# Turning the experts' outputs one step later, directly ahead of the next input's transposes

## The chip, the cores and the metric

One Trainium2 chip, one of its cores. The metric is the device time of one execution in microseconds (us); lower is better. Engines are named as in the profile: PE (TensorE matmul), PEld (its weight loads), DVE (VectorE), ACT (ScalarE), POOL (GpSimd), SP (SyncE, here only a DMA queue). L12 is line 12 of the kernel.

## What is computed

`reference()` is a "macaron" block on x of 16 x 256 tokens with 128 channels:

```python
x = x + 0.5 * ffn(layernorm(x))      # phase 0 of the experts
x = x + attention(layernorm(x))
x = x + 0.5 * ffn(layernorm(x))      # phase 1 of the experts
# ffn: route each token to 2 of 8 experts (hyperbolic distance to centroids), then
h = gelu(x @ W1[e] + b1[e])          # 128 -> 512, exact gelu
y = h @ W2[e] + b2[e]                # 512 -> 128
out = sum over the 2 experts of weight * y
```

The attention has 16 heads of 64, a causal mask and a low-rank key/value path.

## The kernel before, in words

**Phases.** Routing, experts 0 (`moe(0)`), attention, routing of the second pass (most of it inside the attention), experts 1 (`moe(1)`), final additions and the store of the result. Every engine runs its own hand-written program; semaphores join them. Nothing plans the order at run time: an engine does what stands next in its program, and a wait holds up all that stands behind it.

**Experts.** The 8192 (token, expert) pairs stand in DRAM lists sorted by expert, in 23 blocks of 512 rows (`BLOCKS`), each block of one expert. A block has four steps (`FC` = 4, c = 0 to 3), one for each 128 of the 512 hidden features, so a phase has 92 steps; s is the step, n = s // 4 the block. In step s:

- PE runs `layer1(s)` (three float32r matmuls of 512 columns, L664 to L666: high and low parts of input and weight), then `layer2_hi(s-2)` (two, L675 and L676) and `layer2_lo(s-3)` (one, L683).
- ACT runs `gelu(s)` (L928) and, for even s, the copy to the high part (L933). DVE runs for odd s the copy to the high part (L1443), and for every s the low part (L1447).

Once a block, around those steps:

- **Input.** `turn_block(n+1)`: PE turns the next block's 512 rows by four float32 transposes (L652) into bank `xT_bank`, behind `layer1` of step c = 1. ACT copies the high part (L921), DVE subtracts the low part (`block_lo`, L1435), and `layer1` of the next block's first step waits for that.
- **Output.** ACT adds the bias at c = 3 of block n+1 (`output`, L939, sets `y_done`). PE turns the result back by four transposes (`turn_output`, L691) into `yT_bank`, which waits for `y_done` and for DVE to have emptied the bank of the block before (`yout_done`). DVE multiplies by the routing weight (`output`, L1466, sets `yout_done`). POOL writes the 512 rows to DRAM with four indirect DMAs (`store_output`, L500). DVE's `weigh` (L1456 to L1459) at c = 2 works out rows and weights.

Before the change, `turn_output(n-2)` stands at c = 0 of block n on PE, and `output(n-2)` at c = 0 on DVE.

**Around a phase.** SP loads weights and inputs ahead (L395, L403) and, at two fixed places in a phase and after it, reads finished rows back (`fetch`, L387) once their stores have landed; DVE adds them to x (`add_back`, L1507 and L1509) at c = 3 of blocks 15 and 19 of a phase. In phase 0 DVE and PE also prepare the first attention sequence (L1515 to L1547, L704, L695) from block 16 on. POOL's program goes straight from the last `store_output` of phase 0 to the attention: its first work there (L542) divides the first softmax, and PE turns those (L815) before anything else of that head. After phase 1, the last `fetch` waits for the last store, DVE adds, and SP stores the result.

The change touches the PE program `moe` (L728 to L751) and the DVE program `moe` (L1469 on). ACT's, POOL's and SP's programs stay as they are.

Of the kernel before, what the change touches and what calls it, by code (L numbers as in the profile page):

```python
# [18 lines left out]
def macaron_block(nc, x, w_down, wq, wuk, wuv, w_out, centroids, wp_t, wp, bp, w, bias, out):  # L19
# [3 lines left out]
    FC = w.shape[2] // (2 * P)  # L23
# [11 lines left out]
    BLOCKS = (TOP * TOKENS - E) // BLOCK + E  # L35
# [16 lines left out]
    with ctx:  # L52
# [521 lines left out]
        def _(pe):  # L574
# [72 lines left out]
            def turn_block(n):  # L647
                pe.wait_ge(xg_loaded[n % XR], 16 * (n // XR + 1))
                if n > 0:
                    pe.wait_ge(xb_lo_done, n)  # L650
                for q in range(BQ):
                    last = T.transpose(xT_bank[:, q * P:(q + 1) * P], xg[n % XR][:, q, 0:D], ident[:])  # L652
                last.then_inc(xb_mm, 1)

            def layer1(s):
                n, c = s // FC, s % FC
                if c == 0:
                    pe.wait_ge(xb_lo_done, n + 1)
                    pe.wait_ge(w_loaded[n % WR], 16 * (n // WR + 1))
                if s >= 3:  # L660
                    pe.wait_ge(gelu_done, s - 2)
                ws, dst = wring[n % WR], h_bank[s % 3]
                w_hi, w_lo = ws[:, c * P:(c + 1) * P], ws[:, WCOLS + c * P:WCOLS + (c + 1) * P]
                T.matmul(dst, w_hi, xb_hi[n % 2], start=True, stop=False)  # L664
                T.matmul(dst, w_hi, xb_lo[n % 2], start=False, stop=False)  # L665
                T.matmul(dst, w_lo, xb_hi[n % 2], start=False, stop=True).then_inc(l1_done, 1)  # L666

            def layer2_hi(s):
                n, c = s // FC, s % FC
                pe.wait_ge(h_hi_done[s % 2], s // 2 + 1)  # L670
                if c == 0 and n >= 2:
                    pe.wait_ge(y_done, n - 1)
                ws = wring[n % WR]
                at = HALF + c * P
                T.matmul(y_bank[n % 2], ws[:, at:at + P], h_hi[s % HR], start=c == 0, stop=False)  # L675
                T.matmul(y_bank[n % 2], ws[:, WCOLS + at:WCOLS + at + P], h_hi[s % HR], start=False, stop=False) \  # L676
                    .then_inc(l2_hi_done, 1)

            def layer2_lo(s):
                n, c = s // FC, s % FC  # L680
                pe.wait_ge(h_lo_done, s + 1)
                at = HALF + c * P
                T.matmul(y_bank[n % 2], wring[n % WR][:, at:at + P], h_lo[s % HR], start=False, stop=c == FC - 1) \  # L683
                    .then_inc(l2_lo_done, 1)

            def turn_output(n):
                pe.wait_ge(y_done, n + 1)
                if n > 0:
                    pe.wait_ge(yout_done, n)
                for q in range(BQ):  # L690
                    last = T.transpose(yT_bank[:, q * P:(q + 1) * P], y_sb[n % 2][:, q * P:(q + 1) * P], ident[:])  # L691
                last.then_inc(yT_mm, 1)
# [6 lines left out]
            def turn_tokens(b):  # L699
                pe.wait_ge(norm_done, b + 1)  # L700
                if b > 0:
                    pe.wait_ge(v_done[1], QT * b)
                for t in range(QT):
                    last = T.transpose(aux_bank[:, t * P:(t + 1) * P], xn[:, t, :], ident[:])  # L704
                last.then_inc(x_mm, 1)

            def latents(b):
                pe.wait_ge(x_lo_done, b + 1)
                three_passes(aux_bank[:, 0:SEQ], [m[:] for m in wd_hl], x_hl[b % 2]).then_inc(lat_mm, 1)

            def values(b, half, t):

                if half == 0 and t == 0:
                    pe.wait_ge(lat_lo_done, b + 1)

                    if b > 1:
                        pe.wait_ge(dot_2, b - 1)
                else:
                    if half == 1 and t == 0:
                        counted = sum(group_slot(g) + COUNT2_AT < PAIRS * b - 1 for g in range(LAST_GROUP))  # L720
                        if counted > 0:
                            pe.wait_ge(taken_2, counted)
                    n = half * QT + t - 1
                    pe.wait_ge(v_done[n // QT], QT * b + n % QT + 1)
                three_passes(aux_bank, [m[:, t * P:(t + 1) * P] for m in lat_hl[b % 2]],
                             [m[:, half * HALF:(half + 1) * HALF] for m in wuv_hl]).then_inc(v_mm, 1)

            def moe(f):  # L728
                s0, s1 = f * STEPS, (f + 1) * STEPS
                turn_block(f * BLOCKS)  # L730
                for s in range(s0, s1 + FC + 1):
                    n, c = s // FC, s % FC
                    if s < s1:
                        layer1(s)
                    if c == 0 and n - 2 >= f * BLOCKS:
                        turn_output(n - 2)
                    if c == 1 and n + 1 < (f + 1) * BLOCKS:
                        turn_block(n + 1)

                    if f == 0 and c == 3:  # L740
                        if n == FIRST_LN + 1:
                            turn_tokens(0)
                        if n == FIRST_LN + 2:
                            pe.wait_ge(att_lo, len(att_hl) + 1)
                            latents(0)
                        if n in (FIRST_LN + 3, FIRST_LN + 4):
                            values(0, 0, n - FIRST_LN - 3)
                    if s0 <= s - 2 < s1:
                        layer2_hi(s - 2)
                    if s0 <= s - 3 < s1:  # L750
                        layer2_lo(s - 3)  # L751
# [99 lines left out]

            routing()
            moe(0)
            for i in SLOTS:
                attention_slot(i)
            moe(1)


# [206 lines left out]
        def _(dve):  # L1065
# [367 lines left out]
            def block_lo(n):  # L1433
                dve.wait_ge(xb_hi_done, n + 1)
                V.tensor_tensor(xb_lo[n % 2], xT_bank, xb_hi[n % 2].bitcast(F32), ALU.subtract).then_inc(xb_lo_done, 1)  # L1435

            def split_h(s):
                k = s % HR
                if s % 2 == 1:
                    dve.wait_ge(gelu_done, s + 1)  # L1440
                    if s >= HR:
                        dve.wait_ge(l2_hi_done, s - HR + 1)
                    V.tensor_copy(h_hi[k], h_f[k]).then_inc(h_hi_done[1], 1)  # L1443
                if s >= HR:
                    dve.wait_ge(l2_lo_done, s - HR + 1)
                dve.wait_ge(h_hi_done[s % 2], s // 2 + 1)
                V.tensor_tensor(h_lo[k], h_f[k], h_hi[k].bitcast(F32), ALU.subtract).then_inc(h_lo_done, 1)  # L1447
# [21 lines left out]
            def moe(f):  # L1469
                s0, s1 = f * STEPS, (f + 1) * STEPS  # L1470
                block_lo(f * BLOCKS)
                for s in range(s0, s1 + FC + 1):
                    n, c = s // FC, s % FC
                    if s < s1:
                        split_h(s)
                        if c == 1 and n + 1 < (f + 1) * BLOCKS:
                            block_lo(n + 1)
                        if c == 2:
                            weigh(f, n)
                    if c == 0 and n - 2 >= f * BLOCKS:  # L1480
                        output(n - 2)
                    if c == 3 and n - f * BLOCKS in ADD_AT[0:2]:
                        add_back(f, ADD_AT.index(n - f * BLOCKS))

                    if f == 0 and n == FIRST_LN and c == 2:
                        dve.wait_ge(back_done, 1)
                        ln_stats(0)
                    if f == 0 and c == 1:
                        if n == FIRST_LN + 1:
                            ln_apply(0)  # L1490
                        if n == FIRST_LN + 2:
                            x_lo(0)
                        if n == FIRST_LN + 3:
                            lat_lo(0)
                        if n in (FIRST_LN + 4, FIRST_LN + 5):
                            values_0(0, n - FIRST_LN - 4)
# [35 lines left out]
            def x_lo(b):  # L1532
                dve.wait_ge(x_hi_done, b + 1)
                hi, lo = x_hl[b % 2]
                V.tensor_tensor(lo, aux_bank[:, 0:SEQ], hi.bitcast(F32), ALU.subtract).then_inc(x_lo_done, 1)
# [163 lines left out]
```

## Time and profile before

| | |
|---|---|
| median of 3 runs | 1146.92 us (1146.75 to 1147.99) |
| the profiled execution's own time | 1146.57 us |
| its span, first to last instruction | 1144.8 us |
| PE busy | 934.9 us, 82% of the span |
| DVE, ACT, POOL busy | 805.6, 681.6, 571.3 us |

The profiled execution lasts 1.77 us longer than its span and is 0.35 us under the median. A row of the trace has a start and a duration in us; rows of one kind are merged ("x4"). Matmuls overlap in the pipeline: what one costs is the distance from its start to the next one's start, not its duration. What stands in brackets is the idle time of the engine ahead of the row and who ended it.

### The profile page before, as it was taken

To read this page: it belongs to the slowest core of one execution; us is meant where nothing else is said; L and a number is where in the kernel's file an instruction comes from. 1 tells how busy PE (TensorE), PEld (TensorE's weight loads), DVE (VectorE), ACT (ScalarE), POOL (GpSimd) and SP (SyncE) were. 2 spreads that over 40 slices of the span, in tenths; PEclk is the share of its full clock that TensorE was granted. 3 is DMA by queue.
4 is the path that set the end of the run, shared out by engine and by line. 5 is a ranking of instruction groups with operands and counts; after the bars stand their busy time and mean duration, and the time that the engine had idled before them with its cause. 6 is when DMAs were issued, how large, how long until landed. Compare 5 with 4: busy or idle time off the path is not lost.

```text
span 1144.8 us, 21284 instructions
## 1 busy us (share of the span) xinstructions
PE 934.9 (82%) x6223; PEld 744.8 (65%) x6223; DVE 805.6 (70%) x3185; ACT 681.6 (60%) x1940; POOL 571.3 (50%) x633
## 2 busy tenths in 40 slices
PE   4655029999979999999999998999989712999992
PEld 3433017777767787877778777777777502777771
DVE  6677827888858666677767677666787652888883
ACT  6122117777667676777776766676767402777771
POOL 1154744666563434344466543665446642466554
PEclk9999999999999999999999999999999955999996
DMA  9711665777645000000000000000000005577874
GB/s 330 306 36 36 226 225 172 238 248 261 204 124 202 2 1 2 2 2 1 4 19 16 6 2 2 15 21 6 2 1 16 22 24 211 186 243 243 260 225 146
DMA packets 58594, 122.68 MB, mean 107 GB/s; under 512 B 8297, under 2 KB 33265, under 8 KB 51569
## 3 DMA queue, kind: packets, MB, share of 16 engines
q1 hardware_dynamic: 47760, 100.38, 26.1%
q0 software_dynamic: 9984, 20.73, 5.3%
q8 instruction: 51, 0.84, 0.3%
q14 instruction: 63, 0.51, 0.1%
q10 hardware_dynamic: 736, 0.22, 0.1%
HBM read 77.67 MB, written 43.63 MB: 106 GB/s over the span
## 4 chain that ended last, share of the span: by engine, by line
PE 60%; DVE 17%; issue 9%; ACT 8%; POOL 4%; DMA 1%; DVEq 0%; POOLq 0%; ACTq 0%; SPq 0%
PE pair L781 6%; PE pair L766 6%; PE pair L815 5%; PE pair L792 5%; ACT big L1020 4%; PE pair L664 3%; PE pair L666 3%; PE pair L665 3%; PE pair L675 3%; PE pair L676 3%; PE pair L683 3%; PE pair L695 3%; PE pair L697 3%; PE pair L696 3%; PE pair L607 2%
## 5 line engine op out<-in xcount | busy, mean ns | idle before, releaser
L542 POOL TENSOR_TENSOR big<-big,row_rec 128x256 f32<-128x256 f32 (+1 forms) x256 | 206.3, 827 | 269.6 <-DVE row_rec L1605 269.6
L1020 ACT ACTIVATE big<-xg_mem,neg_max 128x128 f32<-128x128 f32 (+1 forms) x512 | 226.9, 444 | 153.2 <-DVE neg_max L1571 153.2
L500 POOL DMA_INDIRECT pair_out<-yout_mem,row_i x184 | 189.3, 1029 | 166.2 <-DVE yout_mem L1466 122.9
L492 POOL DMA_INDIRECT lists<-rec,pos_i x128 | 130.1, 1016 | 111.3 <-DVE pos_i L1241 77.4
L928 ACT ACTIVATE big<-pair,bias_at 128x512 f32<-128x512 f32 x184 | 126.8, 689 | 74.6 <-PE pair L666 70.5
L1447 DVE TENSOR_TENSOR ring_lo<-big,ring_hi 128x512 fp32r<-128x512 f32 x184 | 127.5, 693 | 54.9 <-ACT ring_hi L933 44.7
L1571 DVE CUSTOM_DVE_ANT_0 xg_mem<-pair,later 128x128 f32<-128x128 f32 (+1 forms) x512 | 151.9, 352 | 16.2 <-PE pair L766 15.8
L766 PE MATMUL pair<-xg_mem 64*128 64x256 f32 (+1 forms) x1024 | 118.2, 349 | 0.6 <-DVE neg_max L1571 0.6
L766 PEld LDWEIGHTS pair<-xg_mem 64*128 64x128 f32 x1024 | 88.2, 186 | 38.4 <-issue 28.6
L815 PE MATMUL pair<-ident,big 128*128 128x128 f32 x768 | 104.6, 272 | 2.3 <-POOL big L542 2.3
L1020 ACT ACTIVATION_READ_ACCUMULATOR big<-xg_mem,neg_max 128x1 f32 x512 | 95.7, 187 | 0.0
L792 PE MATMUL pair<-w_out_sb,big 128*128 128x128 f32 x512 | 91.0, 300 | 0.0
L1605 DVE RECIPROCAL row_rec<-row_sum 128x4 f32<-128x4 f32 x128 | 22.8, 178 | 96.7 <-ACT big L1020 96.1
L815 PEld LDWEIGHTS pair<-ident,big 128*128 128x128 f32 x768 | 86.9, 140 | 2.5 <-POOL big L542 2.5
L695 PE MATMUL pair<-seq_hl,att_w 128*128 128x256 f32 x256 | 82.6, 323 | 1.9 <-ACT xg_mem L1041 1.9
L652 PE MATMUL pair<-ident,xg_mem 128*128 128x128 f32 x184 | 29.5, 285 | 63.8 <-DMA xg_mem<-lists 63.8
L792 PEld LDWEIGHTS pair<-w_out_sb,big 128*128 128x128 f32 x512 | 66.7, 190 | 21.8 <-issue 21.8
L675 PE MATMUL pair<-ring_hi,wring_mem 128*128 128x512 f32 x184 | 80.0, 435 | 1.0 <-DVE ring_hi L1443 1.0
L664 PE MATMUL pair<-xb,wring_mem 128*128 128x512 f32 x184 | 74.7, 406 | 4.2 <-DVE xb L1435 4.2
L1041 ACT ACTIVATE xg_mem<-pair 128x512 f32<-128x512 f32 x128 | 74.1, 579 | 2.7 <-PE pair L697 2.7
L666 PE MATMUL pair<-xb,wring_mem 128*128 128x512 f32 x184 | 73.2, 398 | 0.0
L665 PE MATMUL pair<-xb,wring_mem 128*128 128x512 f32 x184 | 72.8, 396 | 0.0
(270 smaller groups left out, 2183.9 us busy)
## 6 DMA issues: line engine op xcount, KB each, us to landing
wring_mem<-wrec SPq DMA_DIRECT2D x46, 1024.0 KB, 6.5
lists<-empty SPq DMA_DIRECT2D x46, 264.0 KB, 5.0
xg_mem<-lists SPq DMA_DIRECT2D x46, 264.0 KB, 2.9
stage_mem<-pair_out SPq DMA_DIRECT2D x14, 512.0 KB, 7.8
wrec<-wring_mem SPq DMA_DIRECT2D x4, 1024.0 KB, 9.9
wrec<-att_w SPq DMA_DIRECT2D x4, 1024.0 KB, 12.2
pair_out<-yout_mem,row_i POOLq DMA_INDIRECT x184
x_tok<-in_x SPq DMA_DIRECT2D x4, 512.0 KB, 10.9
```

The lines of the kernel that those rows point to most:

```text
L492: G.indirect_dma_start(lists[f][:, :], bass.IndirectOffsetOnAxis(ap=pos_i[n % 2][:, k, i:i + 1], axis=0), rec[:, t0 + i, :], None).then_in ...
L500: G.indirect_dma_start(pair_out[:, :], to, yout[n % 2][:, q, :], None).then_inc(y_stored[n % 2], 16)
L542: last = G.tensor_tensor(p_sb[k][:, :, cols], p_sb[k][:, :, cols], r, ALU.mult)
L675: T.matmul(y_bank[n % 2], ws[:, at:at + P], h_hi[s % HR], start=c == 0, stop=False)
L695: T.matmul(dst, lhs_hl[0], rhs_hl[1], start=True, stop=False)
L766: last = T.matmul(s_bank[j][:, dst], m[:, q0:q0 + P], m[:, SEQ:SEQ + keys], start=True, stop=True)
L792: last = T.matmul(o_bank[:, t * P:(t + 1) * P], ctx_sb[k][:, t * P:(t + 1) * P], w_out_sb[:, h, :], start=h == 0 and t == 0, stop=h == PAI ...
L815: last = T.transpose(t_bank[j][:, t * P:(t + 1) * P], p_sb[k][:, j, t * P:(t + 1) * P], ident[:])
L928: A(h_f[s % HR], h_bank[s % 3], ACT.Gelu, bias=bias_at[:, n % BLOCKS, c:c + 1]).then_inc(gelu_done, 1)
L1020: last = A(p_sb[k][:, j, cols], s_sb[k][:, j, cols], ACT.Exp, bias=neg_max[:, k, j, t:t + 1], scale=-1.0, accum_out=row_sum[:, k, j, t:t + 1])
L1447: V.tensor_tensor(h_lo[k], h_f[k], h_hi[k].bitcast(F32), ALU.subtract).then_inc(h_lo_done, 1)
L1571: last = V.tensor_tensor_reduce(s_sb[k][:, j, cols], s_bank[j][:, cols], later[:, cols], 1.0, 3e38, ALU.add, ALU.min, accum_out=neg_max[:, ...
```

## The change

In the experts, `turn_output(n-2)` moves on PE from step c = 0 of block n to step c = 1, where it stands behind `layer1` and in front of `turn_block(n+1)`. DVE's `output(n-2)` moves from c = 0 to c = 2, behind `weigh`. Both loops run two steps further, so that the last block's output still has its place.

```diff
@@ PE program, moe
-                for s in range(s0, s1 + FC + 1):
+                for s in range(s0, s1 + FC + 3):
                     n, c = s // FC, s % FC
                     if s < s1:
                         layer1(s)
-                    if c == 0 and n - 2 >= f * BLOCKS:
+                    if c == 1 and n - 2 >= f * BLOCKS:
                         turn_output(n - 2)
                     if c == 1 and n + 1 < (f + 1) * BLOCKS:
                         turn_block(n + 1)
@@ DVE program, moe
-                for s in range(s0, s1 + FC + 1):
+                for s in range(s0, s1 + FC + 3):
                     n, c = s // FC, s % FC
                     if s < s1:
                         split_h(s)
                         ...
                         if c == 2:
                             weigh(f, n)
-                    if c == 0 and n - 2 >= f * BLOCKS:
+                    if c == 2 and n - 2 >= f * BLOCKS:
                         output(n - 2)
```

## Rows read from the trace of the kernel before

**Rows 1.** Busy time by engine, a stretch of phase 1 (stretch, length, PE, PEld, DVE, ACT, POOL, clock)
```profile
1000.00:1050.00 50.00, 50.00 (x244) 39.59 (x243) 41.26 (x90) 38.07 (x60) 31.25 (x31) 1.00 0.75 241
```
**Rows 2.** Timeline of one block in phase 1 (start, duration, engine, line)
```profile
1020.66 0.39 PE L666 MATMUL pair<-xb,wring_mem 128*128 128x512 f32 x1
1020.89 0.60 PE L652 MATMUL pair<-ident,xg_mem 128*128 128x128 f32 x4
...
1021.56 0.39 PE L676 MATMUL pair<-ring_hi,wring_mem 128*128 128x512 f32 x1
...
1024.87 0.68 ACT L939 ACTIVATE y_mem<-pair,bias_at 128x512 f32<-128x512 f32 x1
...
1025.22 0.39 PE L666 MATMUL pair<-xb,wring_mem 128*128 128x512 f32 x1
...
1025.60 0.52 DVE L1443 CAST ring_hi<-big 128x512 fp32r<-128x512 f32 x1
1025.61 0.66 PE L691 MATMUL pair<-ident,y_mem 128*128 128x128 f32 x4
...
1026.33 0.40 PE L676 MATMUL pair<-ring_hi,wring_mem 128*128 128x512 f32 x1
```
**Rows 3.** L691's waits, blocks 2 to 22 of phase 0, then phase 1 (us, times)
```profile
  ACT y_mem L939: 6.7, 16
...
  ACT y_mem L939: 8.0, 19
```
**Rows 4.** Chain that ended last, from phase 0 into the attention (start, duration, what)
```profile
319.49 0.70 DVE yout_mem L1466
320.45 1.00 POOL pair_out L500
321.45 0.30 issue
...
334.76 0.96 POOL pair_out L500
...
335.74 1.63 POOL big L542 x2
```
**Rows 5.** The same chain at the end of phase 1
```profile
1115.85 0.69 DVE yout_mem L1466
...
1116.81 1.00 POOL pair_out L500
...
1131.58 2.28 DMA pair_out<-yout_mem,row_i
```
**Rows 6.** Timeline of DVE behind `weigh` of the last block, phase 0, then phase 1
```profile
323.53 0.42 DVE L1443 CAST ring_hi<-big 128x512 fp32r<-128x512 f32 x1
...
1119.88 0.42 DVE L1443 CAST ring_hi<-big 128x512 fp32r<-128x512 f32 x1
```
**Rows 7.** Timeline around `add_back` of block 15, phase 1
```profile
1070.65 0.69 DVE L1447 TENSOR_TENSOR ring_lo<-big,ring_hi 128x512 fp32r<-128x512 f32 x1 [0.74 <-ACT ring_hi L933]
...
1076.37 0.68 DVE L1466 TENSOR_TENSOR yout_mem<-pair,cw 128x512 f32<-128x512 f32 x1
...
1078.10 0.68 DVE L1435 TENSOR_TENSOR xb<-pair,xb 128x512 fp32r<-128x512 f32 x1
...
1078.84 0.50 PE L664 MATMUL pair<-xb,wring_mem 128*128 128x512 f32 x1 [0.43 <-DVE xb L1435]
```
**Rows 8.** Timeline of PE at three ends of idle time
```profile
337.41 0.76 PE L815 MATMUL pair<-ident,big 128*128 128x128 f32 x5 [2.32 <-POOL big L542]
...
914.18 0.69 PE L630 MATMUL pair<-ident,rec 128*128 128x128 f32 x2 [6.33 <-ACT rec L977]
...
963.69 1.11 PE L652 MATMUL pair<-ident,xg_mem 128*128 128x128 f32 x4 [29.13 <-DMA xg_mem<-lists]
```
**Rows 9.** Busy time by engine and granted clock (the third number from the end) in three stretches
```profile
341.40:345.40 4.00, 4.00 (x35) 3.10 (x33) 2.90 (x12) 2.71 (x10) 1.61 (x2) 1.00 1.09 365
912.00:914.20 2.20, 0.01 (x1) 0.02 (x1) 1.15 (x9) 0.88 (x2) 1.70 (x2) 0.59 0.00 0
970.00:972.00 2.00, 2.00 (x10) 1.59 (x9) 1.72 (x4) 1.56 (x3) 0.00 (x0) 0.90 0.00 0
```

## The prediction

> **What bounds the kernel now.** I read four views. The busy time by stretch comes first: in the middle of an expert phase PE is busy 50.00 of 50 us, DVE 41.26, ACT 38.07, POOL 31.25 [rows 1]. So there a microsecond taken from PE's order of work counts, and the others have cover to give. Next the timeline of a block, read by starts. From L666 over the four input transposes to L676 it is 1020.66 to 1021.56, 0.90 us; over the four output transposes it is 1025.22 to 1026.33, 1.11 us [rows 2]. Same instructions, 0.21 us apart: ACT's bias step L939 runs from 1024.87 to 1025.55, and the transposes that read its result start at 1025.61, 0.39 behind L666 instead of 0.23. The rest is the weight load that could not run ahead. The waits of L691 say how often: of 21 blocks in each phase 16 and 19 had this wait [rows 3]; in the others PE was late for another reason. A block lasts 6.6 us.
>
> Third, the chain that ended last, at the two ends of the phases. There it is not on PE. In phase 0 it leaves DVE's L1466 for block 20 at 319.49, enters POOL at 320.45, and stays there for 12 indirect DMAs in a row, the stores of blocks 20, 21 and 22, the last at 334.76; 0.02 us behind them L542 starts at 335.74, the attention's first work on POOL [rows 4]. In phase 1 the same 12 run from 1116.81, behind L1466 at 1115.85; the last starts at 1131.58, and its landing, the last read-back and the result's store follow [rows 5]. Fourth, PE's idle times and the granted clock, for what a later POOL does to PE.
>
> **PE, middle of a phase.** Nothing is added or removed; two groups of four transposes become one of eight. By then L939 has been done for more than a step, so the wait goes. Inside a group the distance is (0.60 - 0.27) / 3 = 0.11 us (0.27: one transpose's duration on the page of the profile). The joint group costs 0.90 + 4 x 0.11 = 1.34 us; the two apart cost 0.90 + 1.11 - 2 x 0.23 = 1.55, so 0.21 us less in each block that had the wait. No row shows eight in a row. The bounds are 0.15 (only the late start goes) and 0.25; I take 0.21, from the input group, which is the same work without the wait.
>
> **Where that is eaten.** `add_back` keeps DVE busy without a pause from 1070.65 to L1435 at 1078.10, and PE waits for it at 1078.84 [rows 7]. L1466 moves inside this stretch, from 1076.37 to ahead of the additions, so its end stays and PE's gain of that block (16) is lost. The same holds for block 16 of phase 0 and 20 of phase 1; later stalls of phase 0 end by other DVE work whose sum doesn't change. So 15 x 0.21 = 3.15 us in phase 0 and 17 x 0.21 = 3.57 in phase 1.
>
> **DVE, ACT, SP in the middle.** L1466 (0.68) at c = 2 pushes the copy L1443 that starts at 1025.60 by 0.60, to an end near 1026.7. PE's L675 wants it 0.31 ahead of L676 of the next block's c = 1, that is 1021.56 + 6.61 - 0.31 = 1027.9, 0.2 earlier after the change: 1 us of cover. If it went, each block would lose what is missing. ACT's input copy L921 stands behind 0.44 us more of transposes; its reader is a step and a half away. POOL gets each block's output later but the same work, and is busy 31 of 50 us [rows 1]. The two read-backs that SP issues during a phase wait for stores that now land later; their reader `add_back` stands two blocks, 13 us, behind them, and the weights queued after them are loaded blocks ahead. ACT's copy, POOL and SP are costed at nothing.
>
> **The ends of the phases.** This is the term that decides. The last three blocks' stores follow each other on POOL without a gap, so their end hangs on when block 20's L1466 runs, and that moves to behind `weigh` of block 22. There L1443 starts now, at 323.53 and 1119.88 [rows 6]. L1466 then starts 323.53 - 319.49 = 4.04 us and 1119.88 - 1115.85 = 4.03 us later against PE's work [rows 4 to 6]. Blocks 21 and 22 are ready in time as before. Net: phase 0, 4.04 - 3.15 = +0.9 us for the attention's start; phase 1, 4.03 - 3.57 = +0.5 for the end. The price of the 12 stores has a bound below: eleven distances of 0.96 + 0.30 (a short store and the issue gap) are 13.9 us, against 14.31 and 14.77 measured [rows 4, 5], so at most 0.4 + 0.9 less if those that ran long no longer do. I take them as they are, since DVE goes on working beside most of them.
>
> [...]
>
> **The clock at the attention's start.** PE ends phase 0 3.15 us earlier and POOL frees the attention 0.9 us later, so PE's idle time in front of L815, now 2.32 us at a clock that stays at 2.4 GHz, becomes 2.32 + 4.04 = 6.4 us. The nearest row is the idle of 6.33 us that ends at 914.18 [rows 8]: the granted clock of its last 2.2 us is 0.59, which is 1.2 GHz from 912.4 on, 4.5 us into the idle [rows 9]. So I expect 1.2 GHz at L815. How long it stays: in phase 1 PE starts at 963.69, is dense from about 966.3, and is back at 2.4 GHz at 970.4 (0.90 over 970 to 972) [rows 8, 9], so 4.1 to 6.7 us. PE is busy all of 341.4 to 345.4 [rows 9], so half of the cold time is lost: 2.1 to 3.4 us. I take 2.5, because PE is dense from the start here. The bound below is 0 (the clock stays), above 4 (both halves of a restart with gaps).
>
> **Sum.** +0.9 + 0.5 + 2.5 = +3.8 us on the profiled execution's 1146.57, 1150.4; the median stood 0.35 higher, so 1150.7.
>
> **Rivals.**
> 1. *The clock stays at 2.4 GHz.* For it: PE isn't fully idle before those 6.4 us, and no idle between 2.32 and 6.33 us is in the trace. Against: 6.33 did it. Time: 1146.9 + 1.4 = 1148.3, with shorter stores down to 1147.
> 2. *The phases' ends don't matter, PE's gain stands* (the other side). Mechanism: 32 waits of 0.21 us, 6.7 us, at 1146.9 - 6.7 = 1140.2. It decides if POOL had more than 4 us to spare at block 20's store. Against: L542 follows 0.02 us behind the last store [rows 4]. [...]
> 3. *Only one end is paid.* If DVE took block 20's output early enough at one of them: about 1146.9 - 3.2, near 1145.5 with the other net. The same row speaks against it.
> 4. *The copy L1443 becomes late in every block.* Price: what it lacks times 44. Its 1 us of cover would have to be wrong by as much; 0.2 us each would give 1160.
> 5. *The change does nothing to the wait.* Excluded by L939's end at 1025.55 against a start past 1027.
>
> **How the numbers follow.** Forecast 0.72; rival 1, 0.20; rivals 2 and 3 together 0.05; rival 4, 0.03. A measurement of this kernel can tell about 0.2%, 2.3 us, from no change: faster is under 1144.6, slower over 1149.2. Nearly all of the forecast's own range (1149.3 to 1152.9, from a cold cost of 1.5 to 4 and joints of 0.15 to 0.25) is slower, rival 1 is within. So faster 0.05, same 0.23, slower 0.72. The range takes in rival 1 down to 1147.3 and goes up to 1152.9.
>
> **What would show it.** Right: L691 without any wait, directly followed by L652, eight starts 0.11 apart; blocks of 6.4 us instead of 6.6; L1466 behind L1459; POOL's 12 last stores of phase 0 starting some 0.9 us later than 320.45, with PE idle about 6.4 us in front of L815 and a clock of 0.5 behind it for 4 to 6 us; the last store of phase 1 later by the sum. Wrong: an idle of PE under 4 us there, a clock of 1.00 through it, L675 waiting for L1443 in ordinary blocks, or the chain leaving POOL before the twelfth store.

## The result, and the profile after

| | before | after |
|---|---|---|
| median, same chips | 1147.81 us (11 runs, 1146.75 to 1148.89) | 1151.04 us (11 runs, 1149.58 to 1152.39) |
| the profiled execution's own time | 1146.57 us | 1152.04 us |
| its span | 1144.8 us | 1150.1 us |
| granted clock, mean over the span | 0.967 | 0.956 |

The ratio is 1.003 [1.002, 1.0039]: slower by 3.2 us. The forecast was 1150.7 in a range of 1147.3 to 1152.9, so the time lies in it. The trace shows that the sum came out partly by terms that cancel.

**The stages.** Each number is the distance between two starts in the same trace. F is the first L652 of a phase, Y the start of block 20's L1466, A the first L781 of the attention.

| stretch | before | after | difference | forecast |
|---|---|---|---|---|
| phase 0, F to Y | 156.34 | 160.89 | +4.55 | +0.9 |
| twelve stores, Y to last L500 | 15.27 | 14.89 | -0.4 | 0 |
| last store to L815 | 2.65 | 2.65 | 0 | 0 |
| L815 to A | 2.36 | 4.30 | +1.9 | +2.5, with the next ones |
| attention, A to last L781 | 566.59 | 566.65 | +0.1 | |
| to the first L652 of phase 1 | 57.33 | 56.32 | -1.0 | 0 |
| phase 1, F to Y | 152.16 | 152.52 | +0.4 | +0.5 |
| Y to the end | 28.89 | 28.54 | -0.35 | 0 |

The big miss stands in the first line. The two traces also lie further apart (5.3 us) than the medians (3.2): the profiled execution is 1.0 us over its median, and that of before was 1.2 under its own, at a mean granted clock of 0.967 where the 81 executions of that kernel timed beside the experiments have 0.963 on average (0.961 to 0.967).

**The middle of a phase**, busy time by stretch, the same 50 us as [rows 1] and with its columns:

```profile
1000.00:1050.00 50.00, 50.00 (x252) 41.81 (x251) 40.38 (x96) 40.76 (x64) 30.91 (x33) 1.00 0.74 251
```

PE's timeline of one block, as in [rows 2]:

```profile
1030.90 0.39 PE L666 MATMUL pair<-xb,wring_mem 128*128 128x512 f32 x1
1031.13 0.60 PE L691 MATMUL pair<-ident,y_mem 128*128 128x128 f32 x4
1031.56 0.60 PE L652 MATMUL pair<-ident,xg_mem 128*128 128x128 f32 x4
1031.92 0.47 PE L675 MATMUL pair<-ring_hi,wring_mem 128*128 128x512 f32 x1
1032.23 0.40 PE L676 MATMUL pair<-ring_hi,wring_mem 128*128 128x512 f32 x1
...
1037.49 0.60 PE L691 MATMUL pair<-ident,y_mem 128*128 128x128 f32 x4
```

PE is busy 50.00 of 50 us in both kernels; only the count has risen, from 244 to 252. L691 now starts 0.23 behind L666 and nothing stands in brackets. From L666 to L676 the joint group takes 1.33 us (1.34 was forecast). In this stretch six blocks last 6.36 us each, those of before 6.60. DVE's copy, costed at nothing under a cover of 1 us, kept it (DVE's timeline of the same block):

```profile
1029.95 0.69 DVE L1466 TENSOR_TENSOR yout_mem<-pair,cw 128x512 f32<-128x512 f32 x1
1030.56 0.42 DVE L1443 CAST ring_hi<-big 128x512 fp32r<-128x512 f32 x1
```

L1443 ends at 1030.98, 0.94 us before L675 starts.

**The ends of the phases**, the chain that ended last, as [rows 4] and [rows 5] showed it:

```profile
324.08 0.07 DVE cw L1459
...
324.19 0.70 DVE yout_mem L1466
...
325.16 0.96 POOL pair_out L500
...
339.08 0.96 POOL pair_out L500
...
340.07 1.62 POOL big L542 x2
...
341.73 0.47 PE pair L815
...
1121.52 0.70 DVE yout_mem L1466
...
1122.49 0.96 POOL pair_out L500
...
1137.11 2.30 DMA pair_out<-yout_mem,row_i
```

The chain has its old form, with L1466 behind L1459. First to last store is 13.92 us in phase 0 (14.31 before) and 14.62 in phase 1 (14.77 before). The last input group of a phase, L652 for block 22, stands in front of the shifted outputs and so divides F to Y into the blocks and the end. In phase 1, first before the change, then after it:

```profile
1109.03 0.60 PE L652 MATMUL pair<-ident,xg_mem 128*128 128x128 f32 x4
...
1110.86 0.60 PE L652 MATMUL pair<-ident,xg_mem 128*128 128x128 f32 x4
```

| from | phase 0 before | after | phase 1 before | after |
|---|---|---|---|---|
| F to the last L652 | 149.52 | 150.27 | 145.34 | 141.86 |
| the last L652 to Y | 6.82 | 10.62 | 6.82 | 10.66 |

Each end costs 3.8 us, as forecast (4.03, less the 0.21 that block 20 gains itself). The blocks of phase 1 gained 3.48 us, those of phase 0 lost 0.75. L542 starts at 340.07, 4.3 us later than before; 0.9 was forecast, 0.5 with the shorter stores. So 3.8 us are to be found in front of the twelve stores, among the blocks of phase 0.

**Block 16 of phase 0**, PE's timeline, where L704 prepares the attention:

```profile
284.00 0.44 PE L704 MATMUL pair<-ident,xT_r 128*128 128x128 f32 x2 [1.96 <-DVE xT_r L1528]
284.19 0.51 PE L675 MATMUL pair<-ring_hi,wring_mem 128*128 128x512 f32 x1
284.50 0.63 PE L676 MATMUL pair<-ring_hi,wring_mem 128*128 128x512 f32 x1
284.93 0.63 PE L683 MATMUL pair<-ring_lo,wring_mem 128*128 128x512 f32 x1
```

The same place on POOL and DVE:

```profile
281.58 0.96 POOL L500 DMA_INDIRECT pair_out<-yout_mem,row_i  x1 [0.30 <-issue]
282.56 0.74 POOL L515 TENSOR_TENSOR rstd<-var_eps,powers 128x2 f32<-128x2 f32 x1
...
283.33 0.60 DVE L1528 TENSOR_SCALAR xT_r<-x_tok,mean_var,rstd 128x128 f32<-128x128 f32 x2 [1.17 <-POOL rstd L515]
```

Read from the bottom: DVE waits 1.17 us for POOL's L515, which is two columns wide and stands in POOL's program behind the four stores of block 14. Before the change it ran at 282.52 and DVE came for it at 285.31, without a wait; PE's idle time before L704 was 0.73 us. Now block 14's output is made two steps later in its block while PE and DVE are 3.2 us further on: L515 runs at the same time as ever, and DVE stands there at 282.16. Behind the wait the matmuls of 512 columns go 0.43 us apart instead of 0.23. The granted clock says why (busy time by stretch, the clock is the third number from the end):

```profile
284.50:287.80 3.30, 3.30 (x9) 2.64 (x8) 2.25 (x8) 0.89 (x2) 1.42 (x2) 0.50 0.60 119
308.50:311.70 3.20, 3.20 (x9) 2.44 (x8) 2.25 (x8) 0.00 (x0) 1.32 (x2) 0.50 0.06 18
336.00:341.70 5.70, 1.86 (x8) 1.35 (x6) 1.44 (x10) 2.63 (x11) 4.76 (x7) 0.50 0.14 46
341.80:345.80 4.00, 4.00 (x17) 3.08 (x17) 1.37 (x6) 1.57 (x3) 2.17 (x3) 0.50 0.79 217
```

There are two falls of the granted clock from 1.00 to 0.50 that the forecast did not have (it and the expectations write 2.4 and 1.2 GHz; the profile gives the shares alone), 3.4 us long each, behind waits of 1.96 us (L704) and 1.8 us (a later L695), and the forecast one, from 335.7 to 345.9. PE is busy 3.30 of 3.30 and 3.20 of 3.20 us in the first two; with its matmuls 0.43 us apart for 0.23, each costs half its length by estimate, 1.7 us. With the 1.2 us of wait that makes 4.6 us, against a steady gain that was larger than forecast too. The wait behind which the second fall stands is not new: before the change L695 waited 1.70 us in the same place, and no fall followed.

**The attention's start**, PE's timeline:

```profile
335.10 1.11 PE L766 MATMUL pair<-xg_mem 64*128 64x256 f32 x8 [2.77 <-DVE neg_max L1571]
336.82 0.58 PE L695 MATMUL pair<-seq_hl,att_w 128*128 128x256 f32 x1 [0.61 <-ACT xg_mem L1041]
...
341.73 1.54 PE L815 MATMUL pair<-ident,big 128*128 128x128 f32 x6 [3.26 <-POOL big L542]
...
346.03 0.65 PE L781 MATMUL pair<-y_mem,work 128*64 128x256 f32 x4
```

PE does not idle 6.4 us before L815 but in three pieces: 2.77, 0.61 and 3.26, 6.64 together. Before the change the same three were 0.63, 1.03 and 2.32, 3.98 together, so the idle time grew by 2.7 us and not by 4.0: after what it lost at L704 and in the falls, PE reaches its first L695 of the attention 0.8 us later than before and not 3.15 sooner. The first piece comes from DVE's timeline:

```profile
333.15 0.69 DVE L1466 TENSOR_TENSOR yout_mem<-pair,cw 128x512 f32<-128x512 f32 x1 [6.54 <-DMA pair_out<-yout_mem,row_i]
333.76 0.28 DVE L1571 CUSTOM_DVE_ANT_0 xg_mem<-pair,later 128x128 f32<-128x128 f32 x1
```

L1466 of block 22 waits 6.54 us until block 20's stores have landed, because `yout` has two buffers, and the attention's L1571 is queued behind it on DVE.

### The profile page after: what moved, and what is told of

The parts are those of the page before. It is cut to its first block, busy times and chain, and to the rows that moved or that the text cites. A ratio compares the mean times of both kernels' runs of the same rounds, so it can differ in the third digit from the quotient of the medians.

```text
span 1150.1 us, 21284 instructions
## 1 busy us (share of the span) xinstructions
PE 932.6 (81%) x6223; PEld 754.5 (66%) x6223; DVE 799.1 (69%) x3185; ACT 686.3 (60%) x1940; POOL 564.1 (49%) x633
## 4 chain that ended last, share of the span: by engine, by line
PE 60%; DVE 16%; issue 9%; ACT 8%; POOL 5%; DMA 1%; POOLq 0%; DVEq 0%; ACTq 0%; SPq 0%
PE pair L781 6%; PE pair L766 6%; PE pair L815 5%; PE pair L792 5%; ACT big L1020 4%; PE pair L664 3%; PE pair L666 3%; PE pair L665 3%; PE pair L676 3%; PE pair L675 3%; PE pair L683 3%; PE pair L695 3%; PE pair L697 3%; PE pair L696 3%; POOL pair_out L500 2%
## 5 line engine op out<-in xcount | busy, mean ns | idle before, releaser
L542 POOL TENSOR_TENSOR big<-big,row_rec 128x256 f32<-128x256 f32 (+1 forms) x256 | 206.3, 827 | 270.9 <-DVE row_rec L1605 270.9
L500 POOL DMA_INDIRECT pair_out<-yout_mem,row_i x184 | 182.5, 992 | 176.9 <-DVE yout_mem L1466 133.7
L1447 DVE TENSOR_TENSOR ring_lo<-big,ring_hi 128x512 fp32r<-128x512 f32 x184 | 124.5, 691 | 59.1 <-ACT ring_hi L933 49.6
L1571 DVE CUSTOM_DVE_ANT_0 xg_mem<-pair,later 128x128 f32<-128x128 f32 (+1 forms) x512 | 151.9, 352 | 14.6 <-PE pair L766 14.4
L766 PE MATMUL pair<-xg_mem 64*128 64x256 f32 (+1 forms) x1024 | 119.1, 351 | 2.8 <-DVE neg_max L1571 2.8
L766 PEld LDWEIGHTS pair<-xg_mem 64*128 64x128 f32 x1024 | 88.8, 187 | 41.0 <-issue 31.0
L815 PE MATMUL pair<-ident,big 128*128 128x128 f32 x768 | 105.3, 273 | 3.3 <-POOL big L542 3.3
L815 PEld LDWEIGHTS pair<-ident,big 128*128 128x128 f32 x768 | 87.4, 141 | 3.6 <-POOL big L542 3.6
L695 PE MATMUL pair<-seq_hl,att_w 128*128 128x256 f32 x256 | 83.0, 324 | 1.5 <-ACT xg_mem L1041 1.5
L652 PE MATMUL pair<-ident,xg_mem 128*128 128x128 f32 x184 | 29.5, 286 | 63.0 <-DMA xg_mem<-lists 63.0
L675 PE MATMUL pair<-ring_hi,wring_mem 128*128 128x512 f32 x184 | 77.2, 419 | 1.5 <-DVE ring_hi L1443 1.5
L664 PE MATMUL pair<-xb,wring_mem 128*128 128x512 f32 x184 | 74.8, 406 | 4.2 <-DVE xb L1435 4.2
L921 ACT ACTIVATE xb<-pair 128x512 fp32r<-128x512 f32 x46 | 27.5, 599 | 81.4 <-issue 44.8
L666 PE MATMUL pair<-xb,wring_mem 128*128 128x512 f32 x184 | 73.9, 402 | 0.0
```

The lines of the kernel that those rows point to most:

```text
L500: G.indirect_dma_start(pair_out[:, :], to, yout[n % 2][:, q, :], None).then_inc(y_stored[n % 2], 16)
L542: last = G.tensor_tensor(p_sb[k][:, :, cols], p_sb[k][:, :, cols], r, ALU.mult)
L695: T.matmul(dst, lhs_hl[0], rhs_hl[1], start=True, stop=False)
L766: last = T.matmul(s_bank[j][:, dst], m[:, q0:q0 + P], m[:, SEQ:SEQ + keys], start=True, stop=True)
L815: last = T.transpose(t_bank[j][:, t * P:(t + 1) * P], p_sb[k][:, j, t * P:(t + 1) * P], ident[:])
L1571: last = V.tensor_tensor_reduce(s_sb[k][:, j, cols], s_bank[j][:, cols], later[:, cols], 1.0, 3e38, ALU.add, ALU.min, accum_out=neg_max[:, ...
```

## The experiments

Every kernel here was timed in 5 rounds beside the kernel before, whose median was 1147.7 to 1148.0 in each group. A diff stands against the changed kernel unless it says "before". e1 to e4 ran first and together.

**e1: the last three blocks' outputs back at c = 0.**

```diff
-                    if c == 1 and n - 2 >= f * BLOCKS:
+                    if c == (0 if n >= (f + 1) * BLOCKS - 1 else 1) and n - 2 >= f * BLOCKS:
```
(DVE the same, with 2 for 1.)

> The change in blocks 2 to 21, but the outputs of blocks 20, 21 and 22 turned and scaled at step c = 0 on PE and DVE, as before. Theory A (the whole loss sits in the last three blocks' stores, which follow DVE's output of block 20 back to back, and in the idle time that they give PE): that output runs where it ran, 4.0 us earlier at each phase's end than in the changed kernel; PE's saving of 0.21 to 0.25 us in some 30 blocks is left, the clock does not fall in front of L815, so 1147.8 - 5 to - 7 = 1141 to 1143 against 1151.0 of the changed kernel. Theory B (the joint group or DVE's later output loses the time in the middle of the phases, where the profile shows two stretches of 3.4 us at 1.2 GHz): the saving is eaten there and it ends at 1147 or above.

Measured: 1150.81 us, ratio 1.0021 [1.0012, 1.003]. The expectation (1141 to 1143) failed by some 8 to 10 us. POOL's timeline:

```profile
317.20 0.96 POOL L500 DMA_INDIRECT pair_out<-yout_mem,row_i  x1 [2.67 <-DVE yout_mem L1466]
...
336.43 0.96 POOL L500 DMA_INDIRECT pair_out<-yout_mem,row_i  x1 [0.30 <-issue]
337.40 3.18 POOL L542 TENSOR_TENSOR big<-big,row_rec 128x256 f32<-128x256 f32 x4
```

Sixteen stores follow each other without a gap, not twelve: the backlog now begins with block 19, whose output is still the late one. The queue ends at 337.40 for L542, only 2.7 us ahead of the changed kernel's. So "the end hangs on block 20" holds only while block 19 is out of the way, and the whole queue must be moved, which e10 does. The wait before L704 and one fall behind it were in this kernel too.

**e2: only the last three outputs late** (against before, the mirror of e1: `1 if n >= (f + 1) * BLOCKS - 1 else 0` on PE, `2 if ... else 0` on DVE).

> The opposite part alone: all blocks as before, only the outputs of blocks 20, 21 and 22 turned at c = 1 and scaled at c = 2. Theory A: +4.0 at each end and some 2 us for the clock at the attention's start, so 1147.8 + 10 = 1158, within 1156 to 1159. Theory B: the ends cost little, 1148 to 1150.

Measured: 1155.34 us, ratio 1.0068 [1.0054, 1.0082], 7.4 us more than before and 2.7 less than expected. The last L652 of phase 1, as above:

```profile
1113.40 0.60 PE L652 MATMUL pair<-ident,xg_mem 128*128 128x128 f32 x4
```

It stands 146.14 us behind F, 0.8 later than before, since the clock came back later at the phase's beginning (975.8, 8.6 us behind F; before 970.4, 6.7 behind F). From it to Y are 10.66 us, 6.82 before; in phase 0 10.65 and 6.82. So an end costs 3.8 us by itself, at both ends, the same as in the changed kernel. The attention's start has lost the clock's 2.0 us here too (L815 to L781 4.34 us, 2.36 before). What is missing from the expected 10 us lies elsewhere in this trace: the stores of phase 0 took 0.4 less, its blocks 0.7 and the routing ahead of phase 1 0.9.

**e3 and e4: the change in one phase alone.** Against before, `c == f` and `c == 2 * f` (e3, phase 1) or `c == 1 - f` and `c == 2 - 2 * f` (e4, phase 0).

> The change in phase 1 alone. Theory A: 4.03 at its end against 17 blocks of 0.21 to 0.25, so within 0.5 us of the kernel before, 1147.3 to 1148.5: there is no attention behind this phase whose clock could fall and no layer norm inside it. Theory B: half of the loss of 3.2 us, 1149.4.

> The change in phase 0 alone. Theory A with the clock: nearly all of the loss, 1150.3 to 1151.5; its profile shows 1.2 GHz behind the wait in front of L815 and the layer norm's wait for POOL (L1528 behind L515). Theory B: half of it, 1149.4.

Measured: e3 1147.43 us, 0.9995 [0.9986, 1.0004]; e4 1151.02 us, 1.0028 [1.0016, 1.004]. The whole loss is in phase 0, and both expectations were met. The trace of e4 has at L704 the same wait as the changed kernel, and no fall behind it:

```profile
283.38 0.44 PE L704 MATMUL pair<-ident,xT_r 128*128 128x128 f32 x2 [1.95 <-DVE xT_r L1528]
...
283.89 0.39 PE L676 MATMUL pair<-ring_hi,wring_mem 128*128 128x512 f32 x1
284.12 0.40 PE L683 MATMUL pair<-ring_lo,wring_mem 128*128 128x512 f32 x1
```

And e3, whose phase 0 is that of the kernel before, has falls that the profile of before did not have, at the attention's start (behind an idle time of 2.31 us; the profile of before had 2.32 there at a clock of 1.00) and in its middle (1.82 us):

```profile
338.70:342.00 3.30, 3.30 (x18) 1.99 (x17) 2.09 (x14) 1.44 (x5) 0.85 (x2) 0.50 1.09 295
707.40:710.60 3.20, 3.20 (x18) 2.87 (x15) 3.04 (x19) 1.86 (x8) 0.32 (x1) 0.50 0.01 3
```

A fall behind 2 us of idleness is thus a matter of the execution, not of the kernel alone: one trace can have it and the next not.

**e5: POOL's L515 one block earlier in its program**, in front of the four stores it was stuck behind.

```diff
-                    if f == 0 and j == FIRST_LN - 1:
+                    if f == 0 and j == FIRST_LN - 2:
```

> The changed kernel with one more edit in POOL's program: the power of the first attention sequence's layer norm (L515) stands ahead of block 14's stores instead of block 15's. Theory: in the changed kernel DVE's L1528 waits 1.17 us for it because block 14's four stores, now later, stand in front of it, and PE's 1.96 us of idle time ahead of L704, followed by 3.4 us at 1.2 GHz, come of that. So the wait in front of L1528 goes, PE's idle there falls to some 0.9 us, and the time to 1148.3 to 1150 (1.2 us less, and up to 1.7 more where the clock stays). Rival (the clock falls there for other reasons, and POOL has 1 us to spare): 1151.

Measured: 1146.41 us, ratio 0.9988 [0.9979, 0.9996]. POOL's timeline:

```profile
278.37 0.83 POOL L515 TENSOR_TENSOR rstd<-var_eps,powers 128x2 f32<-128x2 f32 x1 [3.71 <-DVE var_eps L1520]
```

It now runs as soon as DVE's L1520 has made its input. PE's timeline behind it:

```profile
282.34 0.44 PE L704 MATMUL pair<-ident,xT_r 128*128 128x128 f32 x2 [0.65 <-DVE xT_r L1528]
```

The wait for POOL is gone; 0.65 is left, as 0.73 was before the change. The gain, 4.6 us, is larger than expected; **e13** is the same kernel again, in another group (its label and its text speak of something else, which it does not have):

> Placeholder for the changed kernel with the layer norm's power one block earlier, timed again beside the others of this call: 1146.4 as before if the 4.6 us against the changed kernel are real and not the chip's; its profile is to show 1.2 GHz in front of L815 (1.8 us), so that a version with a warm start would be at 1144.6.

It gave 1147.43 us, 0.9999 [0.999, 1.0008]. By the two ratios this one position in POOL's program is worth 0.3 to 0.4%, 3.6 to 4.8 us: 1.2 of wait, and falls of the clock. Neither trace of this kernel has the fall behind L704. e5's has the one behind L695, and it is the longest of its executions (1149.27 against a median of 1146.41); e13's has none in phase 0. The mean granted clock is known for every execution: 0.9570 over the 11 of the changed kernel, 0.9595 over e5's and 0.9588 over e13's. Over 1150 us that is 2.9 and 2.1 us of full clock, an estimate of what the falls cost, and an upper one, as it counts what of them lies in PE's idle time too (PE is busy 6.13 of the 10 us from 335.8 to 345.8 in the changed kernel). With the wait it makes 4.1 and 3.3 us of the measured 4.6 and 3.6.

**e9: idle transposes keep the clock.** PE turns the identity matrix into a free bank, 20 times ahead of the second head's L766 and 24 times ahead of L815; nobody reads the results.

```diff
+                    if n == 0:
+                        for _ in range(24):
+                            T.transpose(t_bank[0][:, 0:P], ident[:], ident[:])
```

> The changed kernel with 44 transposes of the identity that nobody reads, 20 ahead of the scores of head 1 and 24 ahead of the wait for the first softmax, so that PE is not idle there. Theory (the clock costs about 2 us at the attention's start): the granted clock stays at 2.4 GHz through L815, from L542 to the second L815 group takes 5.7 us as before and not 7.6, and the time is 1151.0 - 1.9 = 1149.1, within 1148.5 to 1149.7. Rival (PE at 1.2 GHz is hidden by ACT and DVE there): 1151.

Measured: 1148.33 us, ratio 1.001 [1.0002, 1.0019], 2.7 less than the changed kernel. PE's timeline (its lines are shifted by the insertions: L821 is L815, L784 is L781):

```profile
331.42 2.35 PE L763 MATMUL pair<-ident 128*128 128x128 f32 x20
...
335.37 2.78 PE L813 MATMUL pair<-ident 128*128 128x128 f32 x24
339.44 0.87 PE L821 MATMUL pair<-ident,big 128*128 128x128 f32 x6 [1.29 <-POOL big L542]
...
341.79 0.87 PE L784 MATMUL pair<-y_mem,work 128*64 128x256 f32 x8
```

L821 to L784 is 2.35 us, as L815 to L781 was before the change, instead of 4.30. The granted clock is 1.00 over all of 331 to 345. Only PE's transposes were added, so the 1.95 us are the clock's, and in this trace it did not fall once PE had work in its idle time. (This trace has falls of its own ahead of that, behind L695's wait at 307.1 and at 327.6, the latter over before the transposes begin.) **e14** takes e5 and e9 together:

> The changed kernel with both repairs: the layer norm's power ahead of block 14's stores, and the 44 dummy transposes ahead of the attention. (The run labelled e13_root_and_dummies had the first repair alone, a second time.) Theory, from the stages of the earlier profiles: 1.9 us from L815 to the first L781 come back, against 1146.4 and 1147.4 for the first repair alone: 1145.0, within 1144.2 to 1145.8, which is 2.5 us below the kernel before and, with the two ends' 4 us still paid, 5 above the kernel with turn_output behind layer2_hi. Rival (the two repairs overlap, since either keeps the clock up): 1146.9.

Measured: 1145.39 us, ratio 0.9981 [0.9972, 0.999]: both losses taken out, the changed kernel beats the one before, with its late ends still in it.

**e10: all outputs from block 18 on back at c = 0** (`n >= (f + 1) * BLOCKS - 5` in e1's edit), so that no late block stands in front of the last stores.

> The changed kernel, but from block 18 of each phase on the turn and the output stand at c = 0 again, so that POOL has five blocks to catch up. Theory (POOL can catch up only its 1.2 us of idle time a block, which is why reverting the last three alone gave 1150.8): the stores of blocks 20 to 22 follow block 20's output again without backlog, L542 comes 1 to 2.5 us earlier than before, one wait of 1 us for the bank at the switch is paid. 14 blocks of 0.25 in each phase less that, less the layer norm's wait of 1.2: 1147.8 - 3.8 = 1144, within 1143 to 1146. Rival (the loss is not in the backlog): 1150 to 1151.

Measured: 1144.32 us, ratio 0.9977 [0.9965, 0.9988]. L542 starts at 334.16, 5.9 us earlier than in the changed kernel. PE's idle time before L815 is short again (1.38 us), and the clock is 1.00 through it and behind it (331.0 to 338.2; L815 to L781 2.37 us), though it had been 0.50 from 327.6 to 331.0. With the backlog out of the way the steady gain of phase 0 arrives at the attention, which e1 was meant to show. The 12 executions spread from 1141.13 us at a mean clock of 0.967 to 1147.81 at 0.959: the slower ones are those with the lower mean clock.

**e11: the wait taken away without moving DVE.** Against before; the output's transposes stay at c = 0 and step behind `layer2_hi`, whose two matmuls give ACT the time it lacked.

```diff
-                    if c == 0 and n - 2 >= f * BLOCKS:
-                        turn_output(n - 2)
...
                         layer2_hi(s - 2)
+                    if c == 0 and n - 2 >= f * BLOCKS:
+                        turn_output(n - 2)
```

> From the kernel before: turn_output stays at c = 0 and DVE's output too, but on PE it stands behind layer2_hi (L676) instead of in front of L675. Theory: PE reaches it 0.46 us later, past the end of L939, so the wait goes as in the changed kernel, while DVE's output, the stores and all that hangs on them keep their place: 32 to 35 blocks of 0.21 us, 6.7 to 7.5 us, all kept: 1140.3 to 1141.1. Rival (the saving comes from joining the two groups and not from the missing wait): 1147.8.

Measured: 1140.13 us, ratio 0.9933 [0.992, 0.9945]. Timeline of one block:

```profile
1026.83 0.68 ACT L939 ACTIVATE y_mem<-pair,bias_at 128x512 f32<-128x512 f32 x1
...
1027.63 0.39 PE L676 MATMUL pair<-ring_hi,wring_mem 128*128 128x512 f32 x1
...
1027.86 0.60 PE L691 MATMUL pair<-ident,y_mem 128*128 128x128 f32 x4
```

L939 ends at 1027.51, the transposes start at 1027.86 and 0.23 behind L676: no wait. In phase 1 L691 has this wait 4 times, where before had it 19 [rows 3]. DVE's place is as before, and L542 starts at 331.07 (before: 335.74).

**e7: the two groups joined, but DVE's output at c = 1** (against before, `c == 1` in both programs, on DVE behind `block_lo`).

> The changed kernel with DVE's output at c = 1, behind block_lo, in place of c = 2. Theory: block 20's output then stands some 1.8 us behind its old place and not 4.03, block 14's stores start earlier by 2.2 us so that L1528 no longer waits for POOL: 2.2 us less at each end, 1.2 us less for the layer norm and the falls of the clock behind it: 1151.0 - 4.4 - 1.2 to - 3 = 1142.5 to 1145.5. Rival (the place of the turn on PE matters, not that of the output on DVE): 1150 to 1151.

Measured: 1140.36 us, ratio 0.9938 [0.9924, 0.9952], better than expected. PE's order is exactly that of the changed kernel; DVE's L1466 stands one step sooner. Phase 0 F to Y is 153.67 us against 160.89, and the last L652 of phase 1 to Y 7.97 against 10.66. So the joined groups on PE cost nothing, and this one step on DVE is worth 10.7 us. DVE's timeline at block 20:

```profile
316.88 0.68 DVE L1466 TENSOR_TENSOR yout_mem<-pair,cw 128x512 f32<-128x512 f32 x1
```

**e12: e11 with 22 idle transposes before L815.**

> The kernel with turn_output behind layer2_hi (1140.1), with 22 transposes of the identity ahead of the first softmax's wait, 2.4 us of PE work in the 2.7 us of idle time there. Theory: its attention still starts at 1.2 GHz (5.84 us from L542 to the first L781, 4.03 with a warm PE), since PE ends phase 0 earlier; the dummies keep 2.4 GHz and give 1.8 us: 1138.3, within 1137.8 to 1139. Rival: PE is not last there, 1140.1.

Measured: 1140.28 us, ratio 0.9937 [0.9924, 0.9951]; 1138.3 was expected. PE's timeline (L810 the idle transposes, L818 is L815):

```profile
331.04 3.80 PE L810 MATMUL pair<-ident 128*128 128x128 f32 x22
334.68 0.82 PE L818 MATMUL pair<-ident,big 128*128 128x128 f32 x6
```

The clock had fallen to 0.50 at 330.2, ahead of the filler: the 22 took 3.80 us instead of 22 x 0.11, and L818 came 1.1 us later than L542 allowed. Of the 1.9 us that L818 to L781 gained (2.30 against 4.18 in e11), 1.1 were lost ahead of it; the 0.8 left do not show in medians of 5. e9 had filled the earlier gap too.

## Why the prediction was right or wrong, point by point

- **PE in the middle of a block: right in mechanism, the term slightly small.** The wait for L939 went, the joint group took 1.33 us where 1.34 was worked out. A block gained 0.24 (6.60 to 6.36), not 0.21; the joint group accounts for 0.22 of it. The rest that the forecast gave to the weight load stands in the trace of before: L691's first load waited 0.42 us for L939 and started at 1025.61 with its transpose, L652's at 1020.66 with L666.
- **DVE's copy L1443: right.** 0.94 us of cover left of 1.
- **The ends, +4.04 and +4.03: right, in place and in size.** L1466 stands behind L1459 at both ends, and an end costs 3.8 us with block 20's own gain taken off, in both phases of the changed kernel and of e2. The net of phase 1, +0.36 for +0.5, has two misses in it that cancel: the blocks gained 4.2 us and not 3.57, and the clock came back 8.4 us behind F (977.4) and not 6.7, which cost 0.75. e3 shows that net as nothing that can be measured.
- **"Later stalls of phase 0 end by other DVE work whose sum doesn't change", and "POOL ... costed at nothing": wrong, and the largest miss.** POOL's list was thought of as stores alone. It has L515 in it, behind the stores that the change delays, with DVE's L1528 and PE's L704 queued behind. The cover was 285.31 - 283.64 = 1.7 us (DVE's arrival against the end of L515), and DVE comes 3.15 us earlier. It cost 1.2 us at L704, and in this execution 1.7 more by the fall behind it; 1.7 by the fall behind L695, whose wait was there before the change, is not shown to be its doing. e5 and e13 give its worth as 3.6 to 4.8 us.
- **The clock at the attention's start: right that it falls, the term too large.** 1.9 us instead of 2.5, by the trace and again by e9. The single idle time of 6.4 us was wrong: block 22's L1466 waits for block 20's landing and brings part of it forward, and PE came to the attention 0.8 us later, not 3.15 sooner, so the idle time grew by 2.7 us in all. That the granted clock fell anyway hits the forecast by another road. The clock fell at 335.7, in front of the second part.
- **The twelve stores: taken as unchanged, became 0.4 and 0.15 us shorter.** The bound of 13.9 was reached in phase 0, where every distance is 0.96 + 0.30. In phase 1 three stores stayed long (1.44, 1.03 and 1.12 us), beside DVE's additions L1507 and L1509. Together that is 0.5 us less, and not the 0.4 + 0.9 that the bound allowed. DVE's work beside the stores, the forecast's reason to leave them as they were, is not shown to lengthen them: in phase 1 the stores at 1122.49 and 1123.75 took 0.96 us beside L1447 and L1466, in phase 0 those at 334.02 and 336.55 took 0.96 beside L1571.
- **The sum: near, but not for its reasons alone.** Between the traces there are +5.3 us where +3.8 was forecast: too little in phase 0 (+4.55 for +0.9), too much at the clock and the stores, and 1.0 us that the routing ahead of phase 1 took less, which no step spoke of (its code is unchanged, and it takes 56.3 to 57.5 us in the traces of all these kernels). Between the medians there are 3.2: the trace of before had fewer falls than most of its executions. And 1150.7 lies 0.3 from 1151.04 although 3.8 lies 0.6 from 3.2, because the median of before, 1146.92 in three executions, came out at 1147.81 in eleven. So much of the closeness is luck.
- **Rivals.** 1 (the clock stays): the traces of the changed kernel, e1, e4, e5 and e13 all have the fall; but e3, with the old phase 0, has a fall there too (3.4 us long, L815 to L781 3.17 us), so a fall at this place does not need the change; with it the fall was longer (10.2 us in the changed kernel's trace). 2 (the ends don't matter, 1140.2): false for this change. PE issued more per microsecond here (252 matmuls in 50 us for 244) and the kernel was slower, since POOL's queue set both ends. But its 1140.2 is what e11 (1140.13) and e7 (1140.36) reach, which keep the gain and leave the ends alone (e11) or nearly so (e7, 1.15 us each). 3, 4 and 5: none showed. (Rival 3's 1145.5 is no sum of the prediction's own terms: without the end of phase 0 they give 1144.3, without that of phase 1 1146.7.)

**What stays open.** What makes a clock fall behind an idle time of 2 us in one execution and not in the next; whether the change makes the fall behind L695 more frequent, or the retimed phase only met it in this trace; the last 0.3 to 0.5 us of what L515's place is worth.

## What to carry to other kernels

An operation that is moved back on one engine moves back everything that the next engine's program has queued behind its consumer: go through that program line by line for small operations that belong to another chain, and give each its cover (L515's place here: 3.6 to 4.8 us). Take a wait away with the shortest move that does it: two matmuls in front of the transposes gave 7.5 us, a full step's delay of the output lost 3.2. Where an in-order queue drains at the end of a phase, look for the block with which the backlog begins, and move that one and all before it that would run into it (e10 1144.32 us, e1 1150.81).

## What had not been expected of the hardware

The granted clock fell from 1.00 to 0.50 for 3.4 us behind idle times of 1.8 to 2.0 us, in some executions only: behind L704's wait in the changed kernel and in e1, not in e4 nor in e9, with the same idle time of 1.95 us in e4; behind L695's wait of 1.8 us in the changed kernel, e4, e5 and e9, not in e1, e13 nor e14. In e9 and e10 it fell for 3.4 us at 327.6, where PE had come through three idle times of 0.68 to 0.87 us (between 321 and 327.3) and none longer. Across the 12 executions of e10 the mean granted clock went from 0.967 to 0.959 and the time up by 6.7 us. Transposes of the identity, 0.11 us apart, held the clock at 1.00 across a gap (e9, from 331 to 345), but did not bring it back at once when they began behind a fall (e12: 22 from 331.04 on in 3.80 us, the clock 0.50 until 333.6).
